# A new order of the side work between the attention units of a fused attention and MLP kernel

**Profile.** One profiled execution on the slowest core, in us unless ns is written; L12 is line 12 of the kernel. 1 busy time (PEld: TensorE's weight loads), 2 busy tenths in 40 slices (PEclk: granted clock), 3 DMA queues, 4 the chain that ended last, 5 costly groups with the idle time before them and its releaser, 6 DMA issues.

```text
span 1039.7 us, 20862 instructions
## 1 busy us (share of the span) xinstructions
PE 897.6 (86%) x7946; PEld 324.3 (31%) x7946; DVE 526.7 (51%) x1698; ACT 814.8 (78%) x884; POOL 186.2 (18%) x220
## 2 busy tenths in 40 slices
PE   5498898898989989898898889989898898989992
PEld 4133233332323323232333323333332333323221
DVE  6253555545456454555545455554645645455335
ACT  3398788787877878788887978878787887878990
POOL 0221303021030301303021030302103021130000
PEclk8599999998999999899999989999999999999995
DMA  5985644719264381744629264461825538173000
GB/s 109 170 126 103 115 74 76 107 51 132 55 102 67 75 117 46 121 71 74 105 56 127 55 110 61 95 106 50 125 63 87 82 72 122 44 117 51 7 6 6
DMA packets 83220, 86.72 MB, mean 83 GB/s; under 512 B 9267, under 2 KB 79508, under 8 KB 83092
## 3 DMA queue, kind: packets, MB, share of 16 engines
q1 hardware_dynamic: 81574, 84.73, 48.2%
q0 software_dynamic: 1536, 0.54, 0.3%
HBM read 60.04 MB, written 25.18 MB: 82 GB/s over the span
## 4 chain that ended last, share of the span: by engine, by line
PE 62%; DVE 14%; issue 10%; ACT 6%; DMA 4%; DVEq 2%; SPq 1%; POOL 0%; POOLq 0%
PE acc L632 29%; PE scores L616 15%; PE stage L529 5%; PE stage L538 5%; ACT probs L494 5%; DMA k_scratch<-k_parts 2%; DVE xn L872 2%; PE stage L645 2%; DVE gate_act L1025 2%; DVE k L813 1%; DVE x_scale L1005 1%; ACT gate_tanh L499 1%; DMA y_t<-ctx_t 1%; DVE k_parts L815 1%; DVE acc_sb L960 1%
## 5 line engine op out<-in xcount | busy, mean ns | idle before, releaser
L494 ACT ACTIVATE probs<-scores 128x1024 f32<-128x1024 f32 (+1 forms) x832 | 790.5, 1031 | 186.6 <-PE scores L616 186.4
L632 PE MATMUL acc<-probs,v_ones 128*18 128x512 f32 (+1 forms) x3328 | 451.4, 615 | 0.5
L616 PE MATMUL scores<-q_rows,k_rows 50*128 50x256 bf16 (+1 forms) x3328 | 264.9, 278 | 16.7 <-DMA q_rows<-s_scratch 13.2
L616 PEld LDWEIGHTS scores<-q_rows,k_rows 50*128 50x128 bf16 (+1 forms) x3328 | 131.3, 97 | 398.2 <-ACT probs L494 314.0
L427 POOL TENSOR_TENSOR rstd<-var_eps,minus_half 128x2 f32<-128x2 f32 x32 | 23.9, 748 | 391.5 <-DVE var_eps L868 391.5
L813 DVE TENSOR_SCALAR_CACHE_REDUCE k<-stage 128x512 f32<-128x512 f32 (+1 forms) x60 | 34.5, 576 | 110.5 <-PE stage L529 110.5
L632 PEld LDWEIGHTS acc<-probs,v_ones 128*18 128x18 f32 (+1 forms) x3328 | 56.3, 96 | 100.5 <-ACT probs L494 42.1
L437 POOL DMA_DIRECT2D s_scratch<-shift_parts x16 | 8.9, 558 | 349.0 <-DVE shift_parts L954 349.0
L857 DVE COPY v_ones<-stage 128x256 f32<-128x256 f32 (+1 forms) x120 | 39.3, 369 | 49.6 <-PE stage L538 45.9
L529 PE MATMUL stage<-y_t,kv_sb 97*128 97x512 f32 (+1 forms) x120 | 58.6, 571 | 0.9 <-DMA y_t<-ctx_t 0.9
L538 PE MATMUL stage<-kv_sb,y_t 97*128 97x128 f32 (+1 forms) x390 | 58.6, 289 | 0.0
(11 more groups left out here) (127 smaller groups left out, 650.8 us busy)
## 6 DMA issues: line engine op xcount, KB each, us to landing
k_rows<-k_scratch SPq DMA_DIRECT2D x192, 128.0 KB, 4.8
k_rows<-k_scratch SPq DMA_DIRECT2D x96, 144.2 KB, 5.7
k_scratch<-k_parts SPq DMA_DIRECT2D x32, 384.0 KB, 6.1
y_t<-ctx_t SPq DMA_DIRECT2D x15, 600.4 KB, 4.7
k_scratch<-k_parts SPq DMA_DIRECT2D x16, 432.8 KB, 6.7
q_rows<-q_scratch SPq DMA_DIRECT2D x96, 64.0 KB, 2.3
q_scratch<-q_parts SPq DMA_DIRECT2D x16, 192.0 KB, 6.9
x_in<-x SPq DMA_DIRECT2D x16, 128.0 KB, 4.6
```

What stands on the lines that cost most here:

```text
L494: act.activation(probs[0:n, probs_slot(par, u), :], scores[0:n, SLOTS[par][u], :], ACT.Exp, scale=SCORE_SCALE).then_inc(exped, 1)
L616: last = pe.matmul(scores[0:KEYS[t], SLOTS[par][u], a * BANK + i * SQ:a * BANK + (i + 1) * SQ], k_rows[rows, par, p, t * P:t * P + KEYS[t] ...
L632: last = pe.matmul(acc[32 * c:32 * c + VW, :], v_ones[0:n, par, t, g * STRIPS + c, :], pair, start=(t == 0), stop=(t == TILES - 1))
```

**Timings so far.**

| What | Value |
|---|---|
| Time, median of 3 runs (range) | 1040.23 us (1037.97 to 1042.26) |
| Time of the profiled execution, and its span | 1041.66 us, 1039.7 us |
| TensorE matmul busy | 897.6 us, 86% |
| ScalarE busy | 814.8 us, 78% |
| VectorE busy | 526.7 us, 51% |
| GpSimd busy | 186.2 us, 18% |
| Mean granted TensorE clock | 0.95 of full speed |

**Task.**

```python
def _layernorm(x, axis=-1, eps=1e-05):
    m = jnp.mean(x, axis=axis, keepdims=True)
    v = jnp.var(x, axis=axis, keepdims=True)
    return (x - m) / jnp.sqrt(v + eps)

# x (16, 256, 128), ctx_768 (16, 1601, 96), float32; 16 heads of 8
def _L0_xattn_ref(x, y, wq, bq, wk, bk, wv, bv, wo, bo):
    q = (x @ wq + bq).reshape(B, Sq, H, D).transpose(0, 2, 1, 3)
    k = (y @ wk + bk).reshape(B, -1, H, D).transpose(0, 2, 1, 3)
    v = (y @ wv + bv).reshape(B, -1, H, D).transpose(0, 2, 1, 3)
    scores = jnp.einsum('bhqd,bhkd->bhqk', q, k) / jnp.sqrt(jnp.asarray(D, x.dtype))
    attn = jax.nn.softmax(scores, axis=-1)
    out = jnp.einsum('bhqk,bhkd->bhqd', attn, v)
    out = out.transpose(0, 2, 1, 3).reshape(B, Sq, E)
    return out @ wo + bo

def _weight_quant(w):
    scale = 1.0 / jnp.clip(jnp.mean(jnp.abs(w)), 1e-05)
    wq = jnp.clip(jnp.round(w * scale), -1.0, 1.0) / scale
    return w + jax.lax.stop_gradient(wq - w)

def _act_quant(x):
    scale = 127.0 / jnp.clip(jnp.max(jnp.abs(x), axis=-1, keepdims=True), 1e-05)
    xq = jnp.clip(jnp.round(x * scale), -128.0, 127.0) / scale
    return x + jax.lax.stop_gradient(xq - x)

def _bitlinear(x, w):
    return jnp.einsum('bsi,oi->bso', _act_quant(x), _weight_quant(w))

# w_gate and w_up (512, 128), w_down (128, 512)
def _L0_ffn_ref(x, w_gate, w_up, w_down):
    gate = jax.nn.silu(_bitlinear(x, w_gate))
    up = _bitlinear(x, w_up)
    return _bitlinear(gate * up, w_down)

x = x + _L0_xattn_ref(_layernorm(x, axis=-1), ctx_768, ...)
x = x + _L0_ffn_ref(_layernorm(x, axis=-1), ...)
```

**Modification.** The stages get another order. The keys' first piece moves from unit 3 to unit 1; x and q of the next batch come before the quantised x; q no longer stands between gate and up; the third piece of values moves ahead of the first group's output, and the first half of h is turned at unit 37, ahead of the second gate at 41. VectorE's long functions are cut into pieces, placed between the bank copies: `quantise_x` becomes five, `quantise_h` three, and the sum of x and its bias leaves `x_normal`. ScalarE takes the tanh of a gate one exponential earlier, ahead of that of the unit scored beside the gate. No arithmetic is added or left out.

```diff
--- before.py
+++ after.py
@@ -77,10 +77,10 @@
 
 
 
-STAGE_AT = {"k0": 3, "out1": 5, "k1": 7, "o": 9, "wo": 11, "k2": 13, "k3": 15, "x": 17, "xq": 19, "gate0": 21,
-            "q": 23, "up0": 25, "v0": 27, "v1": 29, "bound": 31, "flag": 33, "out0": 35, "gate1": 37, "h0": 39,
-            "up1": 41, "v2": 43, "v3": 47, "h1": 49, "down": 51}
-MAXIMUM_AT = STAGE_AT["out0"]
+STAGE_AT = {"k0": 1, "out1": 5, "k1": 7, "o": 9, "wo": 11, "x": 13, "k2": 15, "q": 17, "k3": 19, "v0": 21,
+            "xq": 23, "gate0": 25, "up0": 27, "v1": 29, "bound": 31, "flag": 33, "v2": 35, "h0": 37, "out0": 39,
+            "gate1": 41, "up1": 43, "v3": 45, "h1": 49, "down": 51}
+MAXIMUM_AT = STAGE_AT["v2"]
 STAGE_ORDER = sorted(STAGE_AT, key=STAGE_AT.get)
 
 MLP_ORDER = ["out1", "o", "wo", "xq", "down"]
@@ -502,7 +502,8 @@
                 for u in range(UNITS):
                     exp_unit(b, par, u)
                     for t in range(TH):
-                        if mlp and u == STAGE_AT[f"gate{t}"]:
+
+                        if mlp and u == STAGE_AT[f"gate{t}"] - 1:
                             tanh_gate(b - 1, t, stage)
 
             batches(act, iteration)
@@ -727,7 +728,7 @@
                         if prep and u == STAGE_AT[f"k{i}"]:
                             make_k(n, i, stage_use(b, f"k{i}"))
                     if prep and u == MAXIMUM_AT:
-                        exact_maximum(n, 1 - par, stage_use(b, "out0"))
+                        exact_maximum(n, 1 - par, stage_use(b, "v2"))
                     for i in range(len(V_STEPS)):
                         if prep and u == STAGE_AT[f"v{i}"]:
                             make_v(n, i, stage_use(b, f"v{i}"))
@@ -877,11 +878,11 @@
                 dve.wait_ge(x_loaded, DMA * (n + 1))
                 moments_of(x_in, stats, moments, var_eps, var_ready)
 
-            def x_normal(n, par):
+            def x_bias(par):
+                dve.tensor_tensor(x_bo[:, par, :, :], x_in[:, :, :], bo_sb.unsqueeze(1).to_broadcast([P, TH, E]), ALU.add)
+
+            def x_normal(n):
                 dve.wait_ge(rstd_ready, n + 1)
-                if is_first(n):
-                    dve.wait_ge(consts_in, DMA)
-                dve.tensor_tensor(x_bo[:, par, :, :], x_in[:, :, :], bo_sb.unsqueeze(1).to_broadcast([P, TH, E]), ALU.add)
                 normalise(xn, x_in, moments, rstd).then_inc(xn_ready, 1)
 
             def take_x(n):
@@ -994,25 +995,33 @@
                 dve.reciprocal(scale[:, :], unit[:, :])
                 dve.drain()
 
-            def quantise_x(f):
-
+            def normalise_x(f):
                 dve.wait_ge(rstd2_ready, f + 1)
                 normalise(xn2, x2, moments2, rstd2)
+
+            def largest_x():
                 dve.drain()
                 dve.tensor_reduce(x_max[:, :], xn2[:, :, :], AX.X, ALU.max, apply_absolute_value=True)
+
+            def scale_x():
                 dve.drain()
                 scale_of(x_max, x_unit, x_scale)
                 dve.tensor_scalar(x_scale[:, :], x_scale[:, :], QMAX, None, ALU.mult)
                 dve.tensor_scalar(x_unit[:, :], x_unit[:, :], 1.0 / QMAX, None, ALU.mult)
-                dve.drain()
+
+            def round_x():
+                dve.drain()
+                for t in range(TH):
+                    dve.tensor_scalar(xn2[:, t, :], xn2[:, t, :], x_scale[:, t:t + 1], MAGIC, ALU.mult, ALU.add)
+                dve.drain()
+                dve.tensor_scalar(x_q[:, :, :], xn2[:, :, :], MAGIC, QMAX, ALU.subtract, ALU.min)
+                dve.drain().then_inc(xq_ready, 1)
+
+            def units_of_x():
                 dve.tensor_scalar(gate_half[:, :], x_unit[:, :], half_gate[:, 0:1], None, ALU.mult)
                 dve.tensor_scalar(up_unit[:, :], x_unit[:, :], w_mean[:, 1:2], None, ALU.mult)
-                for t in range(TH):
-                    dve.tensor_scalar(xn2[:, t, :], xn2[:, t, :], x_scale[:, t:t + 1], MAGIC, ALU.mult, ALU.add)
                 dve.drain()
                 dve.tensor_tensor(h_unit[:, :], gate_half[:, :], up_unit[:, :], ALU.mult)
-                dve.tensor_scalar(x_q[:, :, :], xn2[:, :, :], MAGIC, QMAX, ALU.subtract, ALU.min)
-                dve.drain().then_inc(xq_ready, 1)
 
             def take_xq(f):
                 dve.wait_ge(xq_turned, f + 1)
@@ -1034,10 +1043,13 @@
                 if bank is stage:
                     taken.then_inc(stage_free, 1)
 
-            def quantise_h(f, *halves):
+            def largest_h(*halves):
                 cols = slice(halves[0], halves[-1] + 1)
                 dve.drain()
                 dve.tensor_reduce(h_max[:, cols], hid[:, cols, :], AX.X, ALU.max, apply_absolute_value=True)
+
+            def scale_h(*halves):
+                cols = slice(halves[0], halves[-1] + 1)
                 dve.drain()
                 dve.tensor_tensor(h_max[:, cols], h_max[:, cols], h_unit[:, cols], ALU.mult)
                 dve.drain()
@@ -1045,6 +1057,9 @@
                 dve.scalar_tensor_tensor(out=h_scale[:, cols], in0=h_scale[:, cols], scalar=QMAX, in1=h_unit[:, cols],
                                          op0=ALU.mult, op1=ALU.mult)
                 dve.tensor_scalar(out_unit[:, cols], out_unit[:, cols], down_unit[:, 0:1], None, ALU.mult)
+
+            def round_h(*halves):
+                cols = slice(halves[0], halves[-1] + 1)
                 dve.drain()
                 for t in halves:
                     dve.tensor_scalar(hid[:, t, :], hid[:, t, :], h_scale[:, t:t + 1], MAGIC, ALU.mult, ALU.add)
@@ -1076,7 +1091,9 @@
             def prepare(n, par):
                 x_moments(n)
                 split_k(0)
-                x_normal(n, par)
+                x_normal(n)
+                dve.wait_ge(consts_in, DMA)
+                x_bias(par)
                 split_k_again(0)
                 split_k(1)
                 dve.tensor_scalar(mask16[:, :], minus_mask, -1.0, None, ALU.mult)
@@ -1122,12 +1139,13 @@
                 n, f, other = b + 1, b - 1, 1 - par
                 if prep:
                     take_k(n, 0)
+                    x_moments(n)
                 else:
                     skip(1)
                 if mlp:
                     copy_acc(f, 1)
                 if prep:
-                    x_moments(n)
+                    x_normal(n)
                 if mlp:
                     take_out(f, 1)
                 else:
@@ -1138,48 +1156,54 @@
                     skip(1)
                 if mlp:
                     take_o(f)
+                    take_wo(f, other)
+                else:
+                    skip(2)
+                if prep:
+                    take_x(n)
+                    x_bias(other)
                 else:
                     skip(1)
                 if mlp:
-                    take_wo(f, other)
+                    normalise_x(f)
+                if prep:
+                    take_k(n, 2)
+                else:
+                    skip(1)
+                if mlp:
+                    largest_x()
+                if prep:
+                    take_q(n)
+                    take_k(n, 3)
+                else:
+                    skip(2)
+                if mlp:
+                    scale_x()
+                    round_x()
+                if prep:
+                    take_v(n, other, 0)
+                else:
+                    skip(1)
+                if mlp:
+                    units_of_x()
+                    take_xq(f)
                 else:
                     skip(1)
                 if prep:
-                    x_normal(n, other)
-                    take_k(n, 2)
-                    take_k(n, 3)
-                else:
-                    skip(2)
-                if mlp:
-                    quantise_x(f)
-                if prep:
-                    take_x(n)
-                else:
-                    skip(1)
-                if mlp:
-                    take_xq(f)
-                else:
-                    skip(1)
+                    reach_of_q(n)
                 if mlp:
                     take_gate(f, 0)
-                else:
-                    skip(1)
-                if prep:
-                    take_q(n)
-                else:
-                    skip(1)
-                if mlp:
                     take_up(f, 0)
                 else:
-                    skip(1)
+                    skip(2)
                 if is_first(b):
                     sum_weights()
+                if mlp:
+                    largest_h(0)
                 if prep:
-                    take_v(n, other, 0)
-                    reach_of_q(n)
                     take_v(n, other, 1)
                 else:
-                    skip(2)
+                    skip(1)
                 copy_acc(b, 0)
                 if prep:
                     take_bound(n)
@@ -1188,22 +1212,32 @@
                     split_shift(n)
                 else:
                     skip(2)
+                if mlp:
+                    scale_h(0)
+                    round_h(0)
```

(65 more changed lines are left out.)

**Estimate beforehand.** TensorE bounds a steady batch; its waits of about 6.4 us a batch fall to 2.9 us, so 3.5 us less in each of 14 full batches, 49 us in all: 992 us predicted, between 978 and 1014 us.

**Outcome.** Faster: a run takes 4.0% less time than it did.

The kernel after takes 998.57 us (median of four runs, 995.13 to 1000.8) against 1039.7 us of the kernel before beside it: a ratio of 0.960, with a 95% interval from 0.9564 to 0.9635. It is 41 us faster, inside the predicted 978 to 1014 us and 6.6 us above the point.

The account below looks back on a forecast made before the run.

Parts of the forecast that it names:

- the quantised x: TensorE's wait at its turn, 2.7 us, nearly vanishes to 0.1 to 0.3 us: chain cut, five more stages before the turn.
- the point: Forecast time of the whole kernel after the change: 992 us.
- The bound: TensorE sets a steady batch's time; its waits, about 6.4 us a batch, are what the change can take from.
- The tanh ahead of an exponential: Gate waits, 1.6 us a batch before h's first half and up to 1.4 before q, leave about 0.4 at each up.
- The wait for the accumulator's copy: TensorE's wait of 0.8 us falls to some 0.5 us, since the keys' copy is out of its way.
- The stall of issue at the branch of the exact maximum: TensorE's 0.8 us of issue there stays and only moves to the third values.
- The new wait at the first half of h: TensorE waits while the third values' copy stands behind scaling and rounding; estimated at 0.6 us.
- The opposite outcome: ScalarE lags at tanh; VectorE holds the bank in four or five places, 1.4 us each: near 1050 us; slower chance 0.04.

**Why the prediction was right, and which step of it was wrong.**

**The bound was read rightly, and the waits of TensorE are the main cause.** The prediction said that TensorE sets the time of a batch and that the change is worth what it takes from its waits for VectorE. Its steady waits fell from 93.3 to 61.5 us over the trace, 32 us, where the median time fell by 41 us (1039.7 to 998.57 us); most of the rest is a faster clock, below. A batch was left with about 4.3 us of them, where the prediction added up 2.9 us: 1.4 us more, and the quantised x alone accounts for 1.7. ScalarE never became the limit: TensorE waited 0.8 us for exponentials in the slots of the scores in the whole trace.

**The tanh ahead of an exponential: right, and only together with the order.** The change lets ScalarE take the tanh of a gate one exponential earlier. The prediction said that this takes most of two waits, 1.6 us a batch ahead of the first half of h and up to 1.4 us ahead of q, and leaves 0.4 us ahead of each up; 0.39 us were measured (9.7 us in 25 waits, 5 of the 30 up stages showing none). With the tanh put back and the rest of the change kept, the kernel took 1023.9 us, 25 us more. The tanh alone on the old kernel gave only 10 us (1031.9 against 1041.6 us): it took the wait ahead of q from 10.1 to 0.8 us, but the second gate stood in VectorE's list behind the rounding of h. The new order with its cut VectorE functions, without the tanh, gave 18 us (1041.6 to 1023.9 us). Apart the two make some 27 us, and together 43 us (1041.6 to 998.6 us).

**The small terms.** The wait for the accumulator's copy was put at 0.5 us and measured 0.33 (5.2 us in 16). The stall of issue at the branch of the exact maximum moved to the third values as said, and was 0.58 us for 0.8. The new wait at the first half of h, behind scaling, rounding and the copy of the third values, was put at 0.6 us and measured 0.84. The opposite outcome that the prediction named, VectorE's longer list holding the bank in four or five new places for 1.4 us each, did not come: the new waits are this one and the one ahead of up.

**The step that failed: the quantised x.** The prediction had TensorE's wait at the turn of the quantised x fall from 2.7 us to 0.1 to 0.3 us, since VectorE's chain for it was cut into pieces and had "five more stages" before the turn. There are five stages between `wo` and that turn where there were three, so two more. The wait measured 1.87 us. The prediction counted stages and one bank copy and had no term for GpSimd, which splits the keys' last piece at that time, and several of the small VectorE steps did not run through it: a scale step on two numbers a partition took 1.17 us for 0.17, and the rounding's first half 1.54 us for 0.48. In the new order the fourth piece of keys, which releases that split, stands just ahead of these steps, as it stood just ahead of the normalising before, so the contention moved along with the chain. Holding the split back until the quantised x was ready, and nothing else, took the new kernel from 998.6 to 973.6 us, with that wait gone. The same on the old kernel took it from 1041.6 to 1009.8 us. The sign was in the profile before: normalising x took 1.53 us where the same shapes took 0.60 elsewhere, and one scale step 0.90 us.

```profile
548.49 1.53 DVE L872 TENSOR_SCALAR xn<-x,moments,rstd 128x128 f32<-128x128 f32 x2
```

The Trainium skill, "SBUF — State Buffer", section "SBUF: two separate sides", calls the port pair that VectorE and GpSimd share an exclusive lock held for a whole instruction, not a split of bandwidth; the trace agrees, the two stretched scale steps of the kernel after ending within 0.03 us of the GpSimd operation that they ran into (531.76 and 531.73 us, 532.55 and 532.53 us).

**The term that was missing: the clock.** The prediction priced waits at their own length. Around many of the longer waits TensorE's granted clock fell from 2.4 to 1.2 GHz for a while, and each such spell cost 1.7 us more, as much again as a short wait. The steady part of the kernel before lost 25.6 us so, the new one 8.5 us: 17 us of gain that the prediction had not counted. With GpSimd's split held back, so that the wait at x was gone in the new kernel and down to 1 us in the old one, they lost nothing and 3.4 us there. That the point came out only 6.6 us low is therefore luck in part: 1.7 us a batch too much was expected of x, some 23 us in 14 batches, and the clock, which it had put at nothing, paid 17 us back.

**What to carry to other kernels.**

Before moving a chain of small VectorE steps, look at what GpSimd does in the slot it is moved to, and compare the durations of equal shapes across the trace: a step at several times its usual length is a collision, and one wait on the other engine can be worth more (25 us here) than half of a reordering. When the limiting engine waits for a chain of three engines, find the second releaser before crediting the first: an earlier tanh helps only where VectorE is free to use it. On TensorE, price a pause by its length and by the slower clock that may follow: in the kernel before, 14 waits for x were 37.5 us, and the spells at half clock, most of them behind these waits, another 25.6 us.

**What the hardware showed that was not expected.**

- Size does not protect a VectorE step from GpSimd, but its kind does. While GpSimd's operation ran from 550.68 to 551.96 us in the kernel before, a reciprocal at 550.84 took its usual 0.17 us, and the multiplication behind it, on two numbers a partition as well, 0.90 us, and so in each of 14 batches:

```profile
550.84 0.17 DVE L994 RECIPROCAL x_scale<-x_unit 128x2 f32<-128x2 f32 x1
551.08 0.90 DVE L1005 TENSOR_SCALAR x_scale<-x_scale 128x2 f32<-128x2 f32 x1
```

GpSimd (POOL) at the same time:

```profile
550.68 1.28 POOL L455 TENSOR_TENSOR k_parts<-k_rest,k_parts 128x577 bf16<-128x577 f32 x1
```

- The clock's cost is uneven: the kernel before paid in 12 places, 15 spells' worth. Nine of the places stand at the wait of 2.7 us for x, which every one of 14 batches had, two behind a wait of 1.7 us at the first half of h, and one behind a wait of only 1.2 us, for the accumulator's copy at 101 us. With GpSimd's split held back in that kernel, the two spells left stand behind the two waits of 1.7 us. The sum changes from run to run, too: of 13 runs of the kernel before, the fastest (1034.2 us) had a mean granted clock of 0.961 and the slowest (1044.1 us) 0.945. What makes one wait drop the clock and the next not was not tried.
